# Default rows of a gather: filled in by ScalarE, or read from the table

### What does this kernel compute?

```python
def _L1_gnn_ref(h, edge_index, edge_attr, W1, b1, W2, b2, Wc, bc):
    w = sigmoid((silu(edge_attr @ W1 + b1) @ W2 + b2)[:, 0])
    loop = jnp.arange(N)
    row = concatenate([edge_index[0], loop]); col = concatenate([edge_index[1], loop])
    ew = concatenate([w, ones(N)])
    deg = segment_sum(ew, col, num_segments=N)
    dinv = where(deg > 0, rsqrt(deg), 0.0)
    norm = dinv[row] * ew * dinv[col]
    msg = (h @ Wc)[row] * norm[:, None]
    return segment_sum(msg, col, num_segments=N) + bc
...
x = _layernorm(x + _L1_gnn_ref(x, ...), axis=-1)
```

### What does the change do?

The value for a node without an edge is no longer BIG but EP plus a number from 0 to 124 (EP = 25088, the rows of `gcn_tab` before). `gcn_tab` gets 128 more rows, each a default row, stored once at the end of the stage that fills the table. The last stage gathers with a bound that takes these rows in. ScalarE's fills, their template and their semaphores go, and GpSimd waits for VectorE's reads instead. The gather of the first layer from another table keeps its bound, so the new values are still out of range there.

```diff
-    gcn_tab = nc.dram_tensor("gcn_tab", (EP, ROW), FP32).ap()
+    gcn_tab = nc.dram_tensor("gcn_tab", (EP + P, ROW), FP32).ap()
...
-                    nc.gpsimd.memset(none_yet[:, :], BIG).then_inc(s_noedge, 1)
+                    nc.gpsimd.iota(none_yet[:, :], pattern=[[0, N // 80 // 125], [1, 125]], base=EP, channel_multiplier=0).then_inc(s_noedge, 1)
...
+                    nc.gpsimd.memset(plain[:, :], 0.0).then_inc(d_plain, 1)
+                    hold(pool, d_plain, 1, pool_gate)
+                    nc.gpsimd.memset(plain[:, D:D + 1], 1.0).then_inc(d_plain, 1)
                     pipeline(pool, EB, SL, SL, [(0, gather)])
...
                     pipeline(sp, EB, SL, SL, [(0, load_mask), (3, store)])
+                    hold(sp, d_plain, 2, sp_gate)
+                    sp.dma_start(gcn_tab[EP:EP + P, :], plain[:, :]).then_inc(d_plain_out, 16)
+                    hold(sp, d_plain_out, 16, sp_gate)
...
-                    nc.gpsimd.memset(fill[:, :, :], 0.0).then_inc(e_tmpl, 1)
-                    hold(pool, e_tmpl, 1, pool_gate)
-                    nc.gpsimd.memset(fill[:, :, D:D + 1], 1.0).then_inc(e_tmpl, 1)
-
                     def gather(b, s, q, last):
-                        hold(pool, e_fill, b + 1, pool_gate)
+                        hold(pool, e_mix, TB * (b + 1 - SL), pool_gate)
...
-                                bounds_check=EP - 1, oob_is_err=False).then_inc(e_rows[s], 16)
+                                bounds_check=EP + P - 1, oob_is_err=False).then_inc(e_rows[s], 16)
...
-                    def refill(s):
-                        nc.scalar.activation(gin[:, s, :, :], fill[:, :, :], ACT.Copy).then_inc(e_fill, 1)
-
-                    def refill_used(g, r, q):
-                        if r % TB == TB - 1:
-                            act.wait_ge(e_mix, g + 1)
-                            refill(r // TB)
-
-                    act.wait_ge(e_tmpl, 2)
-                    for s in range(SL):
-                        refill(s)
-
...
-                    pipeline(act, NT, U, U, [(0, evacuate), (7, std), (1, refill_used), (13, finish)])
+                    pipeline(act, NT, U, U, [(0, evacuate), (7, std), (13, finish)])
```

More of the change, by code:

```diff
@@ L1275, in build @@
         d_pad = sem("d_pad")
+        d_plain = sem("d_plain")
+        d_plain_out = sem("d_plain_out")
         d_out = [sem(f"d_out{s}") for s in range(2)]
@@ L1285, in build @@
             trow = sb("trow", [P, 2, TB, ROW], stack=ph)
+            plain = sb("plain", [P, ROW], stack=ph)
             with nc.Block() as block:
@@ L1392, in build @@
         e_lidx = sem("e_lidx")
-        e_fill = sem("e_fill")
-        e_tmpl = sem("e_tmpl")
         e_rows = [sem(f"e_rows{s}") for s in range(SL)]
@@ L1410, in build @@
             lidx = sb("lidx_e", [P, SL, TB], I32, stack=ph)
-            fill = sb("fill_e", [P, TB, ROW], stack=ph)
             gin = sb("gin_e", [P, SL, TB, ROW], stack=ph)
```

### What did one profiled run look like?

The page is one execution under the profiler, slowest core; times in us unless marked ns, Lnnn a source line. Parts: engine busy times, 40 slices in busy tenths (PEclk is TensorE's granted clock), DMA queues, the critical chain, the costliest instruction groups (busy, mean ns, idle before and its releaser), DMA issues. The chain is left out here.

```text
span 3620.2 us, 68843 instructions
## 1 busy us (share of the span) xinstructions
PE 3089.3 (85%) x16716; PEld 2396.1 (66%) x16716; DVE 2484.8 (69%) x6175; ACT 1712.3 (47%) x3945; POOL 2236.4 (62%) x2370
## 2 busy tenths in 40 slices
PE   4878871699999999999969999999884657999998
PEld 2333330588888888888858888888884545666665
DVE  4233336677777777777758888888884556877877
ACT  1222221122222222222238888888884555777777
POOL 7777776434443334443457777777767766766765
PEclk8998885799999999999989999999996678999999
DMA  5444441011111111111134444444447885666665
GB/s 164 157 155 151 156 146 49 27 47 53 47 46 53 53 51 53 53 42 52 50 84 142 147 147 142 150 144 151 143 136 197 227 225 171 204 203 199 209 203 189
DMA packets 266413, 453.88 MB, mean 125 GB/s; under 512 B 57704, under 2 KB 182602, under 8 KB 265974
## 3 DMA queue, kind: packets, MB, share of 16 engines
q1 hardware_dynamic: 193934, 334.36, 28.5%
q0 software_dynamic: 72128, 118.90, 12.4%
q10 hardware_dynamic: 296, 0.00, 0.0%
HBM read 332.66 MB, written 183.59 MB: 143 GB/s over the span
## 5 line engine op out<-in xcount | busy, mean ns | idle before, releaser
L834 DVE SCALAR_TENSOR_TENSOR acc<-bank,beta_cols_sb,acc 128x256 f32<-128x256 f32 x1176 | 506.2, 477 | 266.5 <-PE bank L897 263.0
L895 PE MATMUL bank<-w_hi,hi 128*128 128x512 f32 x1568 | 615.0, 392 | 15.5 <-POOL lo L766 15.5
L897 PE MATMUL bank<-w_hi,lo 128*128 128x512 f32 x1568 | 610.9, 390 | 0.0
L896 PE MATMUL bank<-w_lo,hi 128*128 128x512 f32 x1568 | 610.8, 390 | 0.0
L1453 POOL DMA_INDIRECT gin_e<-gcn_tab,lidx_e x392 | 400.8, 1022 | 180.5 <-issue 94.9
L1069 POOL DMA_INDIRECT gin<-gat_tab,lidx x392 | 395.3, 1008 | 179.6 <-POOL lidx L1065 84.8
L766 POOL TENSOR_TENSOR lo<-dt,hi 128x1024 fp32r<-128x1024 f32 x49 | 117.2, 2392 | 594.3 <-ACT hi L800 581.2
L807 ACT ACTIVATE acc<-bank,beta_cols_sb 128x256 f32<-128x256 f32 x392 | 164.6, 474 | 655.7 <-PE bank L897 641.7
L1474 PE MATMUL bank<-wc,rt_e 128*128 128x256 f32 x1568 | 409.2, 384 | 0.0
L895 PEld LDWEIGHTS bank<-w_hi,hi 128*128 128x128 f32 x1568 | 294.8, 188 | 75.2 <-issue 15.7
L897 PEld LDWEIGHTS bank<-w_hi,lo 128*128 128x128 f32 x1568 | 294.7, 188 | 61.4
(11 more groups left out here) (228 smaller groups left out, 8124.2 us busy)
## 6 DMA issues: line engine op xcount, KB each, us to landing
x_tab<-xo SPq DMA_DIRECT2D x98, 520.0 KB
xin<-in_x SPq DMA_DIRECT2D x98, 512.0 KB, 3.8
x1in<-x_tab SPq DMA_DIRECT2D x98, 512.0 KB
out_x<-xo_e SPq DMA_DIRECT2D x98, 512.0 KB, 2.9
gat_tab<-grow SPq DMA_DIRECT2D x49, 520.0 KB, 3.7
gcn_tab<-trow SPq DMA_DIRECT2D x49, 520.0 KB
diff_t<-d_t SPq DMA_DIRECT2D x49, 512.0 KB, 3.2
dt<-diff_t SPq DMA_DIRECT2D x49, 512.0 KB, 3.9
```

Source lines behind the costliest of these rows:

```text
L834: nc.vector.scalar_tensor_tensor(acc[:, t % 2, h, :], bank[n][:, h * D:(h + 1) * D], beta_cols_sb[:, 2 * n + h, bass.ds(u, 1)], acc[:, t % ...
L895: nc.tensor.matmul(bank[n][:, :], hi[:, s, a, e], w_hi[:, a, w], start=a == 0, stop=False)
L896: nc.tensor.matmul(bank[n][:, :], hi[:, s, a, e], w_lo[:, a, w], start=False, stop=False)
L897: last = nc.tensor.matmul(bank[n][:, :], lo[:, s, a, e], w_hi[:, a, w], start=False, stop=a == A - 1)
```

### What were the times without the change?

| what | value |
|---|---|
| time, median of 3 runs | 3622.36 us (3621.15 to 3624.08) |
| span of the profiled execution, first to last instruction | 3620.2 us |
| TensorE busy | 3089.3 us (85%) |
| VectorE busy | 2484.8 us (69%) |
| GpSimd busy | 2236.4 us (62%) |
| ScalarE busy | 1712.3 us (47%) |
| DMA traffic | 453.88 MB, mean 125 GB/s |

### Faster or slower?

Run time stayed within half a per cent, down by 0.17%.

Over 19 runs of each kernel the median fell from 3621.53 to 3616.93 us. The ratio after to before is 0.9983 with a 95% interval of 0.9976 to 0.9990, that is 3.6 to 8.7 us less. The profiled execution has a span of 3615.2 us against 3620.2. One run of after at 3767.19 us (granted clock 0.816) and, further down, one at 4021.38 us (0.73) of the kernel with the fill two tiles later count in the medians and are left out of the ratios; the others have a clock of about 0.93.

A forecast was written before the change was run, and what follows sets the result against it. The prediction took GpSimd to pace the last stage at 6.16 us a block (604 us); 3622.4 us less 2.3 for the ramp plus 1 for memset and store gave 3621 us. It predicted 3622 us, range 3615 to 3648.

The forecast's parts named there:

- The terms of the sum: Whole kernel: 3622.4 us, less 2.3 for the last stage's ramp, plus 1 for a new memset and store, gives 3621 us.
- GpSimd paces the stage and hardly waits for the fills: Last stage: GpSimd needs 6.16 us a block, 604 us in all; fills hold the index copy back only 1.2 us.
- the removed 108 us lie almost wholly off the path: Last stage: ScalarE's fills take 108 us, but removing them was to save almost nothing beyond the ramp at the stage's start.
- The start of the stage without its memsets and first fill: Start of last stage: memsets, handover and first fill, 2993.86 to 2996.15 us, were to go, saving 2.3 us.
- the new memset and store: Stage before the last: a small GpSimd memset at its start and a 133 KB store at its end, put at 1 us.
- Gathers with no row out of range cost GpSimd no more.: Last stage: in-range gathers were to cost GpSimd nothing extra, as the stage before takes 998 ns each against 1022 here.
- The DMA share: Last stage: 31.5 MB more was to add some 52 GB/s to 207, raising the share from 0.66 to about 0.83.
- the microsecond or two that were allowed for it: Tail of the last stage: with four blocks of buffers, gathers land in time, at most a microsecond or two later.
- The strongest way to the slow side: Last stage: 232 GB/s as a DMA ceiling makes it 675 us, some 55 us more, 3677 us; slower overall had chance 0.28.

### Why was the prediction right, and the step that it lacked?

The prediction was 3622 us (3615 to 3648), most likely within 0.2% of before. Measured were 3616.93 us against 3621.53, 0.17% less by the ratio of the runs (0.10 to 0.24%). The main cause of those 5 us is not the work that was removed but when VectorE works. GpSimd paces the last stage, and its index copies and gathers are held while VectorE's mix (its sum of a node's own row and the gathered row) runs, if the mix started first. After the change 18 of them start under a mix, while one runs on past their own reading of the indices, instead of 68, and the time they lose beyond their plain length, called stretch here, falls from 9.6 to 3.0 us: 6.6 us gained on the path that sets the end.

That the number is in the range is in part luck. The terms of the sum gave 1.3 us less than before, and the gain came from a term that was not among them. That term was small enough to leave the time 2 us above the lower end of the range.

Point by point:

- GpSimd paces the stage and hardly waits for the fills. Right. The idle time before its gathers is 180.5 us before and 180.4 us after, made of the same short stops. And when ScalarE did the same copies into a buffer that nobody waits for, the kernel after went back to 3622.21 us, a ratio to before of 1.0003 (0.9994 to 1.0012).
- "So the removed 108 us lie almost wholly off the path." This is the step that failed. It looked only at who waits for a fill. But a fill's place in ScalarE's order also changes how often GpSimd's instructions start under a mix. With all fills kept but each two tiles later in ScalarE's order the kernel took 3615.16 us beside 3619.91 of before, as large a gain as without them, and the stretch was 4.5 us. The sum lacked a term of 6.6 us.
- The start of the stage without its memsets and first fill was to give 2.3 us, the new memset and store to cost 1. Of these 1.3 us the handover between the stages shows 0.7 (18.33 to 17.60 us): the 2.3 us went, and the wait for the end of the stage before grew from 16.0 to 17.6 us. But three other kernels with the old handover code took 16.96 to 18.01 us for it. A term of this size can't be read from one execution, and the 1 us stays open.
- "Gathers with no row out of range cost GpSimd no more." Right: 1.00 us undisturbed in both kernels. The rows that it compared, 998 ns a gather in the stage before against 1022 in the last one, held the missing term: the 24 ns make 9.4 us over 392 gathers, of which 2 are the first gathers of the blocks (1.02 us even when undisturbed) and the rest is stretch.
- The DMA share was to rise to about 0.83 and the rate by 52 GB/s, with the rows still landing in time. Right: from 3000 to 3580 us the share went from 0.64 to 0.81 and the rate from 199 to 256 GB/s, 57 more instead of 52. The tail behind the last gather is 22.1 us instead of 21.0, within the microsecond or two that were allowed for it.
- The strongest way to the slow side was 232 GB/s, the highest rate seen, as a ceiling of the stage. It fell: a fortieth of the span reached 266 GB/s. The highest rate that a trace shows is not a ceiling when the engine that issues was the limit there: in that window GpSimd's gathers followed each other at the same 0.30 us without a longer wait. Its price was also summed wrongly: 675 us against 604 plus a tail of 21 is 50 us more, not 55.

Why a mix holds GpSimd: VectorE's mix has two inputs in on-chip memory (SBUF), the node's row and the gathered row, and copy and gather read their indices from it. An iota in the copy's place, which reads nothing, began under a mix (0.19 us of it or more still to run) 24 times and was never longer for it; all 86 copies that did so in the seven other kernels were. The residual addition, which takes one input from PSUM, and the statistics, which read one tile, do not hold GpSimd: before the change 16 copies began with 0.2 us or more of a residual addition still to run and 14 with as much of the statistics, and none took over 0.2 us.

The Trainium skill says the same in "SBUF — State Buffer", section "Who interferes with whom": a VectorE instruction with two SBUF inputs contends with a GpSimd instruction that reads SBUF, not with one that only writes it, and whichever issues first goes first. The copies and the iota of these runs agree, but for starts within 0.1 us of each other: a copy that began 0.01 us ahead of a mix was still held and took 0.49 us. In the other direction a gather that began 0.1 us after a mix made that mix 0.55 us long instead of 0.45 to 0.49. That a gather's reading of its indices falls under it too is shown here by lengths: a mix that ends 0.34 us after the gather's start makes it 1.21 us instead of 1.00, one that ends 0.44 us after it makes it 1.31 us.

What stays open is how a fill's place turns into more or fewer starts under a mix. Shown are the counts (68 with the fill one tile behind the mix, 33 at three, 43 at four, 32 with the fills alone left out, 18 after the change), each from one traced execution. That a fill of 1.06 us delays ScalarE's next copies, which carry TensorE's results from PSUM to SBUF, and through them TensorE and then VectorE, is only argued.

### What carries over to other kernels?

An engine that nobody waits for can still cost time, by moving a third engine's work onto the moments when the pacing engine needs a shared resource. So when the idle time of the pacing engine is equal in two traces, compare the mean length of its instructions by line: 1022 against 1010 ns for the gathers and 218 against 200 for the index copies were the whole result here. Before removing work to gain such a term, try moving it: with the fills two tiles later the kernel gained as much as with the rewritten table (0.14% against 0.17%, with overlapping intervals). The place has to be tried out: with the fills three tiles later the ratio was 0.9997 (0.9988 to 1.0007), no gain that can be told from none.

### What did the runs show of the hardware that was not expected?

- An indirect gather issued by GpSimd costs the same 1.00 us whether some 61% of its rows are out of range or none (the 31.5 MB between the kernels are 30,300 rows of 1040 bytes out of 50000), and the queue's record has 72128 packets in both kernels, with 118.90 MB before and 150.43 MB after. Rows out of range save bytes, not instructions or packets.
- Some 60% of the reads going to 125 rows in one stretch of 130 KB did not slow the gathers: 1.00 us each undisturbed, and 256 GB/s from 3000 to 3580 us.
- A running mix delays a gather by up to 0.3 us, at the start only; mixes that begin after the gather has started don't lengthen it. When the gather starts in the first 0.1 us of the mix, the mix can be the one that is held, for up to 0.1 us.
